# The order of TensorE's work behind the last scores of an attention and feed-forward block

### What is the reference?

```python
x = x + tanh(g_xattn) * xattn(layernorm(x), ctx)     # x, ctx: (4, 256, 256)
x = x + tanh(g_ffn) * ffn(layernorm(x))

# xattn: 16 heads, queries and keys through small latents
kv_c, q_c = kv @ W_kvc, q @ W_dq                     # 64 and 96 wide
scores = (q_nope @ k_nope + rope(q_rope) @ rope(k_rope)) / sqrt(192)
scores = where((k_id <= seg) & (k_id >= seg - 8), scores, -1e30)
out = (softmax(scores) @ v) @ W_o

# ffn: weights in -1, 0, 1; activations rounded to 8 bits, by the row's largest value
h = gelu(silu(bitlinear(x, w1, b1)))                 # 256 -> 1024
return bitlinear(layer_norm(h), w2, b2)              # 1024 -> 256
```

### What does the change do?

TensorE's code behind the last tile's scores is reordered; the functions that it calls and the code of the other engines stay. `attn_out(c, steps)` makes the products of the named steps (two for each step); the call for steps 0 and 1 that stood first is split in two, and each half goes behind the transposes or the values of a later step. The transposes of x of tile 6 and of step 2's probabilities come first, and the up projection of tile 6 (the first product of its feed-forward) moves from behind the values of step 2 to a place ahead of them.

```diff
@@ -1001,15 +1001,18 @@
                         transpose_ternary(f, k)
 
                 def after():
-                    attn_out(F - 1, range(STEPS - lag))
                     transpose_x(F - 2)
                     for k in range(STEPS - lag, STEPS):
-                        if k == STEPS - 1:
+                        transpose_probs(F - 1, k, kts)
+                        if k == STEPS - lag:
                             up(F - 2)
-                        transpose_probs(F - 1, k, kts)
-                        if k > STEPS - lag:
-                            attn_out(F - 1, range(k - 1, k))
+                        else:
+                            attn_out(F - 1, range(1, 2))
                         values(F - 1, k, kts)
+                        if k == STEPS - lag:
+                            attn_out(F - 1, range(1 if lag == 2 else STEPS - 1))
+                    if lag == 2:
+                        attn_out(F - 1, range(STEPS - 2, STEPS - 1))
                     attn_out(F - 1, range(STEPS - 1, STEPS))
                     pe.wait_ge(z_done, 2 * (F - 1))
                     transpose_x(F - 1)
```

### Where does the old version spend its time?

How to read it: one execution, slowest core, us unless ns; L and a number is a source line. 1 busy time by engine, 2 the same in 40 slices (tenths; PEclk the granted TensorE clock), 3 DMA queues, 4 the chain that set the end, 5 groups by cost and what they waited for, 6 DMA issues and landing times.

```text
span 248.2 us, 4518 instructions
## 1 busy us (share of the span) xinstructions
PE 207.4 (84%) x1452; PEld 165.7 (67%) x1452; DVE 190.0 (77%) x434; ACT 149.4 (60%) x450; POOL 151.3 (61%) x222
## 2 busy tenths in 40 slices
PE   1799899989999999998998999899989778233553
PEld 1677788688978877886796788688778554102331
DVE  2587556689786669988988998898899852799951
ACT  2256627737557597759658865966786564554131
POOL 0416626639866478787777878886877860516530
PEclk9999999999999999999999999999999999755557
DMA  6999994000000000000000000000000000000001
GB/s 197 295 219 183 325 387 176 0 0 3 1 3 0 3 3 0 3 0 0 24 1 0 25 0 0 4 21 0 4 22 0 3 21 0 0 0 0 21 25 33
DMA packets 11358, 12.41 MB, mean 50 GB/s; under 512 B 3936, under 2 KB 10336, under 8 KB 11104
## 3 DMA queue, kind: packets, MB, share of 16 engines
q1 hardware_dynamic: 10432, 11.44, 16.6%
q10 hardware_dynamic: 896, 0.61, 0.8%
HBM read 11.00 MB, written 1.05 MB: 49 GB/s over the span
## 4 chain that ended last, share of the span: by engine, by line
PE 44%; DVE 22%; POOL 12%; issue 11%; ACT 8%; DMA 1%; DVEq 0%; SPq 0%; POOLq 0%; ACTq 0%
PE bank_pair L805 7%; PE bank_score L883 5%; POOL h_small L434 4%; DVE h L1233 3%; PE bank_lat L907 3%; DVE z L1209 3%; PE bank_swap L808 3%; DVE neg_max L1296 3%; PE bank_prob L895 3%; POOL prob_room L489 3%; ACT prob_room L653 3%; PE bank_ff L922 3%; PE bank_ff L961 2%; POOL qcat L412 2%; POOL qcat L410 2%
## 5 line engine op out<-in xcount | busy, mean ns | idle before, releaser
L653 ACT ACTIVATE prob_room<-bank_score,neg_max 128x128 f32<-128x128 f32 x128 | 45.3, 369 | 24.4 <-DVE neg_max L1296 24.3
L489 POOL TENSOR_TENSOR prob_room<-prob_room,rsum 128x512 f32<-128x512 f32 x32 | 33.3, 1040 | 26.7 <-DVE rsum L1304 26.4
L410 POOL TENSOR_TENSOR qcat<-qcat,turned 64x256 f32<-64x256 f32 x32 | 30.8, 963 | 11.9 <-DVE turned L1144 11.9
L883 PEld LDWEIGHTS bank_score<-kcat,qcat 128*128 128x128 f32 x256 | 33.7, 192 | 2.3
L805 PE MATMUL bank_pair<-qcT,wcat 96*128 96x128 f32 x256 | 34.0, 276 | 0.0
L883 PE MATMUL bank_score<-kcat,qcat 128*128 128x128 f32 x256 | 33.7, 275 | 0.0
L641 ACT COPY probT_room<-bank_prob 128x512 f32<-128x512 f32 x32 | 19.0, 593 | 21.7 <-PE bank_prob L895 21.5
L805 PEld LDWEIGHTS bank_pair<-qcT,wcat 96*128 96x128 f32 x256 | 31.1, 192 | 0.4 <-DVE wcat L1129 0.2
L412 POOL TENSOR_TENSOR qcat<-qcat,turned 64x256 f32<-64x256 f32 x32 | 29.6, 925 | 2.5
L1140 DVE TENSOR_TENSOR qcat<-bank_pair,cst 128x512 f32<-128x512 f32 x32 | 21.6, 675 | 10.5 <-PE bank_swap L808 10.5
L922 PE MATMUL bank_ff<-m_sb,latT 128*128 128x256 f32 x112 | 27.2, 386 | 0.0
(11 more groups left out here) (164 smaller groups left out, 440.1 us busy)
## 6 DMA issues: line engine op xcount, KB each, us to landing
wo<-in_L_xattn_W_o SPq DMA_DIRECT2D x1, 2048.0 KB, 18.6
w_sb<-in_L_ffn_w SPq DMA_DIRECT2D x2, 1024.0 KB, 9.5
out_x<-y SPq DMA_DIRECT2D x8, 128.0 KB, 1.7
wuq<-in_L_xattn_W_uq SPq DMA_DIRECT2D x1, 768.0 KB, 11.3
ctx_all<-in_ctx ACTq DMA_DIRECT2D x2, 256.0 KB, 4.7
x_all<-in_x SPq DMA_DIRECT2D x2, 256.0 KB, 4.5
cst<-in_consts SPq DMA_DIRECT2D x1, 512.0 KB, 6.6
x_all<-in_x SPq DMA_DIRECT2D x1, 512.0 KB, 8.0
```

The costliest lines, as they stand in the source:

```text
L410: nc.gpsimd.tensor_tensor(odd, odd, add_odd, ALU.add).then_inc(pair_half, 1)
L489: nc.gpsimd.tensor_tensor(p, p, rsum[:, k % 2, :].unsqueeze(2).broadcast_to([P, GROUP, kts * P]), ALU.mult).then_inc(prob_scaled, 1)
L653: last = nc.scalar.activation(prob_of(n, kts)[:, j, :], src[:, j, :], ACT.Exp, bias=neg_max[:, k % 2, j:j + 1], accum_out=esum[:, k % 2, j ...
L883: last = nc.tensor.matmul(bank[:, j * kts * P:(j + 1) * kts * P], qcat[:, k, hh // 2, hh % 2, :], kcat[:, b, hh % 2, 0:kts * P], start=Fal ...
```

### How fast was the old version?

| | |
|---|---|
| time, median of 3 runs | 250.22 us (249.87 to 250.37) |
| the profiled execution's own time | 250.01 us |
| its span in the profile | 248.2 us |
| PE busy (matmul) | 207.4 us, 84% |
| DVE busy | 190.0 us, 77% |
| ACT busy | 149.4 us, 60% |
| POOL busy | 151.3 us, 61% |
| chain that ended last, by engine | PE 44%, DVE 22%, POOL 12%, issue 11%, ACT 8% |

### What did the forecast say?

The finish of the last tile's attention was taken to bound the kernel. From 203.75 us, 6.42 us of products end the last output near 210.17 instead of 211.89: -1.7 us, so 248.5 us, range 247.8 to 249.4.

### What happened to the run time?

The kernel now needs 0.67% less time.

The changed kernel takes 248.47 us, median of five runs (248.36 to 248.89), against 250.34 us for the kernel before in five (249.87 to 250.50). The ratio is 0.9933, 95% interval 0.9910 to 0.9956, which is 1.7 us of 250.34 (1.1 to 2.3). It is estimated from the runs and not from the two medians, which lie 1.87 us apart.

A forecast was written before the change was run, and what follows sets the result against it.

The forecast's parts named there:

- all of the tail hangs on the last attention product: After tile 7's residual VectorE is busy 5.78 and 5.85 of 6.00 us; time won earlier reaches the end nearly whole.
- the products add up without gaps from the up projection on: TensorE before the residual: up projection at 203.75 us, then 6.42 us of gapless products, last output ending near 210.17.
- the copies have cover: Before the last output, each 0.59 us copy of probabilities hides under an output quarter, some 0.95 us, or the up projection.
- the first stop that is left: TensorE's first remaining wait is for ScalarE's copy of x, behind exponentials and latents; up projection estimated at 203.75 us.
- The way to a slower end: Granted clock falls earlier, stays low in last transposes and down products, costing the gain and 0.8 us: 251.0 us; slower 0.04.
- ScalarE's table load: On ScalarE near the last latents: the table load of gelu moves up with them; no size given.

### Why was the prediction right?

**The forecast.** 248.5 us, between 247.8 and 249.4, as a gain of 1.7 us on the 250.22 us known then. Measured were 248.47 us against 250.34, and a ratio of 0.9933 (0.9910 to 0.9956), 1.7 us; the medians lie 1.87 us apart. That the time is met within 0.03 us is in part luck, since the five runs spread from 248.36 to 248.89 us.

**The cause.** The change makes the kernel faster because TensorE's order before the last attention product has less waiting in it. Its three waits of 1.34, 0.73 and 0.47 us became two of 0.53 and 0.22 us, 1.79 us less, and the residual of tile 7 (the instruction of VectorE that adds the last attention output to x) came 1.72 us sooner, counted from the first exponential of tile 7's last step, which both kernels share. All engines are busy as long as before, within 0.3 us.

**That all of the tail hangs on the last attention product.** The prediction took this from VectorE's 2.01 us of idle time before the residual and its 5.8 of 6 us busy behind it. The first is the evidence, the second only a hint: further on the chain that ended last leaves VectorE, and of its last 11.6 us TensorE has 7.6 (1.98, 1.90, 1.97 and 1.74 us, in the changed kernel). Shown: with four extra products, 1.73 us long, put before the last output, the residual came 1.74 us later and the kernel took 250.11 us, as long as the 250.12 of the kernel before; and in five of the six orders of TensorE that were profiled the distance from residual to last instruction is 32.98 to 33.00 us (the sixth has 32.66, for its last down product ran at a higher clock).

**That the products add up without gaps from the up projection on.** Forecast were its start at 203.75 us and 6.42 us from there to 210.17. Measured: start 203.72, then 6.49 us to 210.21. The sum is so close in part because its errors cancel: the up projection took 0.97 us where 0.87 was put, the output 3.92 where 3.87 was put, and the second value product 0.58 where 0.65 was put. The prediction called its terms distances between starts, but the 0.65 and the 1.13 us of the last output are listed durations, and the 0.90 us for a quarter of the output is 0.96 in the trace before (208.68 to 209.64 us). Distances are the right terms even so: the listed durations of the same work in the changed kernel overlap and add up to 7.09 us. The Trainium skill, page "Perfetto Trace Analysis", section "Tensor Engine Instruction (MATMUL, LD_WEIGHTS)", has it that the end of a TensorE instruction is estimated by the profiler and not observed. The trace agrees in so far as two groups of output products are listed with 1.13 and 1.03 us while what follows them starts 0.97 and 0.96 us after they do.

**That the copies have cover.** The 0.59 us copies of probabilities were to run under other work. Before, TensorE waited 0.73 us for the first of them and not for the second; in the changed kernel it waits for neither. With the transposes moved to the front and nothing else, the first copy was already covered by the output of steps 0 and 1; with the up projection ahead of the values, but the 1.34 us wait at the front kept, it was covered by the up projection.

**What the prediction did not say.** It named the copy of x as the first stop that is left; a longer one, 0.53 us for GpSimd's scaling, stands ahead of it, though its end (202.76 us forecast, 202.85 measured) was in the sum. And it gave one sum and no shares. With only the transposes of x and of step 2's probabilities moved first, the residual came 1.46 us sooner (248.62 us); with the 1.34 us wait for the latents kept at the front and the rest of the change made, 1.09 us (249.00 us); with the whole change 1.72 us. The parts add up to more than the whole since both close the same 0.73 us wait. So most of the gain is the two sets of transposes in the wait for latents; up projection and output by quarters add 0.26 us to that, by one trace each. Nor is the up projection's early place a gain: put about 2.5 us later, with the output of step 0 in its place, the residual came 0.39 us sooner still, since TensorE then doesn't wait for the copy of x. That kernel took 247.93 us, which by the times alone is not clear of the change.

**The way to a slower end.** It was a granted clock that falls earlier because TensorE's gap begins earlier. The gap does begin 1.68 us earlier, but the clock fell in the same stretch, from 213 to 214 us (0.91 of full before, 0.90 after, then 0.50). An earlier fall, where one was seen, cost nothing. In the kernel with only the transposes moved first, and in the one with the front wait kept, TensorE ended its last output at 210.00 and 210.25 us and the clock fell already between 212 and 213 us (0.87 and 0.82, then 0.50); the distance from the residual to the end was 33.00 and 32.99 us, as TensorE has nothing to do there until 214.3 us or later. A later fall gave nothing: with four extra products ahead of the last output the clock was still full until 219 us and the last transposes of x took 0.41 instead of 0.66 us, and the distance was again 32.99 us. The last transposes of h and the last down product do lie on the chain, and they ran at 0.50 of full in both kernels.

**ScalarE's table load.** It was expected to move up with the last latents, and did, from 210.73 to 208.72 us. The Trainium skill, page "ScalarE: Activation LUTs", section "What ACT_TABLE_LOAD costs", gives about 1.28 us for the load and about 1.38 us of drain with it. The trace has the 1.28 us, but the copy before the load ends at 208.71 us and gelu starts 1.30 us after the load's start, so no drain is seen on either side of it here. By an estimate with the page's 1.38 us on top, the forecast would still have stood, with some 0.2 us to spare: gelu's two halves end at about 210.6 and at 211.17 us, and VectorE takes them at 212.19 and 212.80.

### What carries over to other kernels?

Where an engine with a fixed order feeds another through a third's copies, write down its waits between the last common point and the instruction that the end hangs on, and fill each with work that is ready; a wait can be saved only once, so the shares of two reorderings must not be added. Work whose own input comes late (here the up projection behind the copy of x) is a poor filler for the first gap, even if its consumer likes it early. Durations of pipelined instructions are best taken as distances between starts, and a rise or delay put in by hand (1.73 us of spare products gave 1.74) shows in one run whether the end hangs on that instruction; the Trainium skill, page "Perfetto Trace Analysis", section "Optimization Strategy", advises the same search for gaps and their semaphores, and this case agrees with 1.79 us of waits closed for 1.72 us of time.

### What was not expected of the hardware?

The granted clock can rise within the very last products. With the up projection late the last down product, eight instructions, took 1.40 us, its clock at 0.65 of full in 241 to 242 us and 1.00 after; in the kernel before and in the changed one the same product took 1.74 us at 0.50. In the kernel before the clock rose too, but from 244 to 245 us (0.73), behind that product; in the changed one it stayed at 0.50 to the end. Whether the order of the work or chance decides this stays open, as each trace is of one execution. The execution was 0.32 us shorter behind the residual for that, which is as much as a part of the reordering gives; so a difference of 0.3 us in one profiled execution is read only after the clock of its last stretch.
